# A selective-scan kernel: where the first tile's gate is computed, and which of the products with C run on POOL

### What does this kernel compute?

```python
xs, gate = split(h @ in_w)
xs = silu(causal_depthwise_conv(xs, 4 taps) + conv_b)
Bm, Cm = xs @ xp_w            # 16 states each (layer 3: a 64 wide "low" part too)
dt = softplus(Bm @ dt_w + dt_b)   # layer 3: low @ dt_w
A = -exp(A_log)
# for each time step, channel (256) and state (16):
h = h * exp(dt * A) + dt * B * x
y = sum over states of h * C
out = ((y + D * xs) * silu(gate)) @ out_w
```

### Which lines change?

For tile 0 the matmuls of the gate move on PE from before the loop to behind unit 7 (layer 3) or 5 (layer 2) of tile 0, and its silu on ACT to behind decay 12 of that tile; the convolution of tile 1 no longer waits for that silu. In layer 3 POOL's units in each tile are 0, 2, 4, 5, 7, 9, 11, 13, 15 where they were the even ones; DVE keeps 1, 3, 6, 8, 10, 12, 14. In layer 2 POOL's units stay the same.

```diff
@@ -1401,7 +1401,7 @@
             else sb("hc", [P, RING, SG, TILE])
         hs = sb("hs", [P, 2, SG, TILE])
         yg = sb("yg", [P, 2, TILE])
-        warm = sb("warm", [P, 3 * NT + 2])
+        warm = sb("warm", [P, 3 * NT + 3])
         names = " ".join(f"b_in{s}" for s in range(RING)) + " " + " ".join(f"c_in{s}" for s in range(RING))
         (block, xs_in, xs_fixed, xs_ready, gate_in, sg_ready, bc_in, low_in, bcf_ready, low_ready, dt_in, dt_taken, abs_ready,
          exp_ready, sp_ready, dt_ready, dtx_ready, bc_stored, da_ready, u_ready, made, cleared, h_ready, hc_ready, hp_ready, y_used,
@@ -1419,7 +1419,7 @@
         b_in, c_in = fetched[:RING], fetched[RING:]
         out_bank = 0 if l3 else 1
         NU = NT * UNITS
-        by_pool = [q % (2 if l3 else 4) == 0 for q in range(NU)]
+        by_pool = [q % UNITS in ((0, 2, 4, 5, 7, 9, 11, 13, 15) if l3 else (0, 4, 8, 12)) for q in range(NU)]
         pool_units = [sum(by_pool[:q]) for q in range(NU + 1)]
         dve_units = [q - pool_units[q] for q in range(NU + 1)]
 
@@ -1431,7 +1431,9 @@
         def _(pe):
 
             def conv(a, h):
-                if a:
+                if a == 1:
+                    pe.wait_ge(dt_taken, 2)
+                elif a:
                     pe.wait_ge(sg_ready, 2 * a)
                 for k in range(TAPS):
                     mm = nc.tensor.matmul(ps_w[:, h], wconv[:, k, h * P:(h + 1) * P], padded_tile(hp, k)(a),
@@ -1439,7 +1441,9 @@
                 mm.then_inc(xs_in, 1)
 
             def gate(a, h):
-                pe.wait_ge(dt_taken, 2 * a + 1 + h)
+                pe.wait_ge(dt_taken, 2 * max(a, 1) + 1 + h)
+                if a == 1:
+                    pe.wait_ge(sg_ready, 2)
                 if h == out_bank and a >= 2:
                     pe.wait_ge(x_done, a - 1)
                 nc.tensor.matmul(ps_w[:, h], w["in_w"][:, DI + h * P:DI + (h + 1) * P], padded_tile(hp)(a),
@@ -1495,8 +1499,6 @@
             project(0)
             step_size(0, 0)
             step_size(0, 1)
-            gate(0, 0)
-            gate(0, 1)
             for i in range(NT):
                 more = i + 1 < NT
                 if more:
@@ -1513,6 +1515,9 @@
                     if n == (5 if l3 else 3) and more:
                         step_size(i + 1, 0)
                         step_size(i + 1, 1)
+                    if n == (7 if l3 else 5) and not i:
+                        gate(0, 0)
+                        gate(0, 1)
                     if n == (9 if l3 else 7) and i:
                         project_out(i - 1)
                     if n == (11 if l3 else 10) and more:
@@ -1592,7 +1597,11 @@
                     step_log(a, 0)
                     step_log(a, 1)
                     exp_table(3 * a + 1)
-                if n == 14:
+                if n == 12 and a == 1:
+                    silu_gate(0, 0)
+                    silu_gate(0, 1)
+                    exp_table(3 * NT + 2)
+                if n == 14 and a:
                     silu_gate(a, 0)
                     silu_gate(a, 1)
                     exp_table(3 * a + 2)
```

### What did one profiled run look like?

How to read it: one execution, slowest core, us unless ns; L and a number is a source line. 1 busy time by engine, 2 the same in 40 slices (tenths; PEclk the granted TensorE clock), 3 DMA queues, 4 the chain that set the end, 5 groups by cost and what they waited for, 6 DMA issues and landing times. The chain is left out here.

```text
span 5023.5 us, 46889 instructions
## 1 busy us (share of the span) xinstructions
PE 3834.9 (76%) x13153; PEld 1754.0 (35%) x13216; DVE 3624.8 (72%) x5296; ACT 2528.0 (50%) x3893; POOL 2951.6 (59%) x2248
## 2 busy tenths in 40 slices
PE   4444466999749978878887799998979777777776
PEld 1111122764315643333332455454433222222222
DVE  5999865115447759999997645445543799999998
ACT  3444431325438866666663244445355555555554
POOL 2888555007254459999994311113430788899887
PEclk7777777999869999999998899889989899999998
DMA  1010211212211134444441423321200344344443
GB/s 50 32 44 17 82 34 39 68 56 76 103 53 55 48 118 153 156 156 152 154 159 63 97 40 44 42 38 40 64 13 30 131 137 137 134 137 136 138 136 100
DMA packets 161265, 434.75 MB, mean 87 GB/s; under 512 B 28102, under 2 KB 51336, under 8 KB 160000
## 3 DMA queue, kind: packets, MB, share of 16 engines
q1 hardware_dynamic: 142368, 377.72, 24.7%
q0 software_dynamic: 18656, 54.26, 3.1%
HBM read 363.67 MB, written 68.68 MB: 86 GB/s over the span
## 5 line engine op out<-in xcount | busy, mean ns | idle before, releaser
L1610 ACT ACTIVATE mb_h<-m_dt,m_a_neg 128x512 f32<-128x512 f32 x1024 | 664.8, 681 | 722.3 <-DVE r L1763 332.0
L1474 PE MATMUL mb_y<-r,m_diag_y 128*128 128x512 f32 x1024 | 543.9, 665 | 272.3 <-POOL r L1690 160.9
L1754 DVE TENSOR_TENSOR_SCAN mb_h<-mb_h,m_u 128x1024 f32<-128x1024 f32 x320 | 733.9, 2294 | 10.4
L1711 POOL TENSOR_TENSOR m_u<-m_bsb,m_dtx 128x1024 f32<-128x1024 f32 x256 | 596.0, 2356 | 21.2 <-DVE mb_h L1754 13.7
L1474 PE MATMUL mb_y<-m_hc,w_common 128*128 128x512 f32 x1024 | 492.9, 621 | 148.9 <-DVE m_hc L1763 89.1
L1711 POOL TENSOR_TENSOR m_u<-m_bsb,m_xs 128x1024 f32<-128x1024 f32 x256 | 598.4, 2359 | 0.0
L1754 DVE TENSOR_TENSOR_SCAN m_hs<-mb_h,m_u 128x1024 f32<-128x1024 f32 x192 | 437.4, 2278 | 0.2 <-POOL m_u L1711 0.2
L2227 DVE TENSOR_REDUCE at_mx<-at_ps_s 128x4 f32<-128x512 f32 (+1 forms) x256 | 243.0, 957 | 231.4 <-PE at_ps_s L2041 231.3
L1474 PEld LDWEIGHTS mb_y<-r,m_diag_y 128*128 128x128 f32 x1024 | 194.8, 206 | 616.1 <-POOL r L1690 238.2
L1690 POOL TENSOR_TENSOR r<-m_hs,m_csb 128x1024 f32<-128x1024 f32 x128 | 305.5, 2387 | 119.4 <-DVE m_hs L1754 118.6
L1474 PEld LDWEIGHTS mb_y<-m_hc,w_common 128*128 128x128 f32 x1024 | 190.0, 195 | 444.3 <-issue 191.3
(11 more groups left out here) (502 smaller groups left out, 8620.6 us busy)
## 6 DMA issues: line engine op xcount, KB each, us to landing
m_bsb<-bc_rows SPq DMA_DIRECT2D x256, 512.0 KB, 4.9
m_csb<-bc_rows SPq DMA_DIRECT2D x256, 512.0 KB, 4.0
at_q<-q_parts SPq DMA_DIRECT2D x144, 128.0 KB
x_slots<-d_zeros SPq DMA_DIRECT2D x8, 1024.0 KB, 5.2
kept_x<-r SPq DMA_DIRECT2D x2, 4096.0 KB, 13.4
xg_xg<-x_slots SPq DMA_DIRECT2D x32, 256.0 KB, 2.6
y_slots<-xg_yo POOLq DMA_DIRECT2D x32, 256.0 KB, 2.3
xl_xg<-x_slots SPq DMA_DIRECT2D x32, 256.0 KB, 2.6
```

The source lines that it names most:

```text
L1474: mm = nc.tensor.matmul(ps_y[:, h], weight, hc[:, q % RING, s], start=False, stop=g == GROUPS - 1 and s == SG - 1)
L1610: ins = nc.scalar.activation(ps_h[:, q % 2, s], dt[:, i % 2, h], ACT.Exp, scale=a_neg[:, n:n + 1])
L1711: nc.gpsimd.tensor_tensor(u[:, q % RING], bsb[:, n % RING], dtx[:, i % 2, h].unsqueeze(1).broadcast_to([P, SG, TILE]), ALU.mult).then_inc( ...
L1754: V.tensor_tensor_scan(flat(to), flat(ps_h[:, q % 2]), flat(u[:, q % RING]), 0.0, ALU.mult, ALU.add).then_inc(h_ready, 1)
```

### What were the times without the change?

| what | value |
|---|---|
| median of 3 runs | 5019.86 us (5018.11 to 5021.06) |
| the profiled execution's own time | 5025.1 us |
| its span in the trace | 5023.5 us |
| busy PE / DVE / ACT / POOL | 3834.9 / 3624.8 / 2528.0 / 2951.6 us |
| layer 2's scan in the trace | about 1799 to 2660 us |
| layer 3's scan in the trace | 3896.5 us to the end |
| DVE scans, 128x1024, mean of one | 2278 ns to SBUF, 2294 ns to PSUM |
| product with C, mean of one | DVE 1224 ns, POOL 2387 ns |

### Faster or slower?

Run time stayed within half a per cent, up by 0.34%.

The changed kernel took 5048.51 us (median of 36 runs), the kernel before on the same chips 5030.05 us (36 runs): ratio 1.0034, 95% interval 1.0024 to 1.0045, so about 17 us slower (12 to 23 by the interval). The profiled execution took 5042.8 us, with a span of 5041.2 us, against 5023.5 us before: +17.7 us.

The account below looks back on a forecast made before the run. The prediction took DVE as the limit (66.50 us of work in a 67.96 us tile); +18 over 15 tiles, +1.2, +0.6, -2.4 and +0.5 summed to +18 on 5019.9, so 5038 us, range 5024 to 5048.

Parts of the forecast that it names:

- a step of +18: Whole kernel: +18 us, summed from +18 over 15 tiles, +1.2, +0.6, -2.4 and +0.5.
- DVE is the limit: Steady tile of the last layer: DVE has 66.50 us of work in 67.96, POOL 60.92.
- a product taken from it is worth about 1.15 us a tile: Last layer: one product per tile fewer on DVE, unhindered 16 x 1.15 = 18 us saved.
- POOL takes the ninth product without becoming the limit: Last layer's tile: POOL gains about 2.4 us, then has about 63.3 us and still fits.
- The two blocks on ACT cost about 2.35 us a tile, net +1.2: Last layer: DVE waits about 1.15 us behind decay 10's block, 1.2 behind decay 14's; +18 over 15 tiles.
- The moved gate block stalls tile 0 once more, +1.2: Tile 0: the moved gate block makes one more stall, +1.2 us.
- The start of layer 3 is 2.4 us shorter: Last layer's start: POOL's first product, done at about 3923.2, ends DVE's wait instead of a decay until 3925.61; -2.4 us.
- The start of the third layer (layer 2) changes by under 1 us: Third layer's start: POOL has two more products there; change under 1 us, entered in the sum as +0.5.
- The last tile adds 0.6 us: Last tile: its last product is now on the slower POOL, adding some 0.6 us.

### Why was the prediction right, and where a term was off?

The forecast was 5038 us, a step of +18 on the 5019.86 us that three runs of the kernel before had given. Over 36 runs that kernel took 5030.05 us and the changed one 5048.51: the step of +17 to +18 was met, while as a bare time 5048.51 lies half a microsecond above the stated 5024 to 5048, since the starting value was 10 us too low.

The main cause of the outcome: in layer 3, units 8 and 12 of each tile went back to DVE, so their PSUM banks come free only after DVE's product and no longer at the end of the scan; ACT's decays 10 and 14 wait for these banks, and each has a block of about 4 us with two table loads behind it (the logarithm behind decay 10, the gate's silu behind decay 14). The following decay is late, and DVE, which is the limit, stands 0.81 and 0.93 us in each tile, 27.2 us in all. That outweighs the product taken from it: a tile grew from 67.96 to 68.75 us. It is shown twice: with nine products on POOL chosen so that units 8 and 12 are among them, the tile took 66.88 us instead of 68.75 and the kernel 0.9974 of the kernel before; with the changed kernel's own nine units and only ACT's blocks moved one unit later, the tile took 66.82 us and the kernel 0.9983.

Point by point:

- *DVE is the limit, and a product taken from it is worth about 1.15 us a tile.* Right: once the waits were gone, tiles took 66.82 and 66.88 us where they took 67.96 before, 1.08 to 1.14 less.
- *POOL takes the ninth product without becoming the limit.* Right: it was busy 63.46 us of a tile, where 63.3 had been forecast. With the same load and the blocks on ACT one unit later, tiles took 66.82 us.
- *The two blocks on ACT cost about 2.35 us a tile, net +1.2.* The mechanism was right, the size too high, and most of that excess was an error in adding. From the start of scan 8 the forecast counted 4.8 us to the end of DVE's product, decay 10 (1.3), the block (4.0) and decay 11 (1.3). That makes 11.4 us to `make` 11, where DVE would come at 10.5, so 0.9 us of waiting; but it went on with 11.6 and 1.15. Measured were 11.37 against 10.46: 0.91 us late. The second block made DVE 1.02 us late instead of 1.2 (`make` 15 began 3.22 us after the scan ahead of it, where 2.20 is usual). Net, a tile grew by -1.14 + 0.91 + 1.02 = 0.8 us; the fourteen tiles between the first and the last gained 11.6 us, where 1.2 a tile gives 17.
- *The moved gate block stalls tile 0 once more, +1.2.* Right in kind, near in size: tile 0 took 77.6 us with the whole change and 76.6 with the unit list alone, 1.0 apart (one trace each).
- *The start of layer 3 is 2.4 us shorter.* Right: 2.3 us.
- *The start of the third layer (layer 2) changes by under 1 us.* Wrong: +3.7 us; +2.5 with the gate's move alone. POOL's path to the first scan did stay the limit, so nothing was won: DVE waited 4.10 us for POOL's u there. What the forecast missed is PE. The convolution of tile 1 ran early, PE then stood 8.27 us waiting for POOL's first product, and its next twelve matmuls (the first sums over the states) took 8.34 us where they had taken 5.42. So the projection of tile 1, and ACT's copy behind it, were late, and DVE waited 2.55 us for the decay behind that copy (L1478 sums the states on PE, L1699 is POOL's product with C, L1752 a part of `make`, L1619 `decay`):

```profile
1832.99 8.34 PE L1478 MATMUL mb_y<-m_hc,w_common 128*128 128x512 f32 x12 [8.27 <-POOL m_hc L1699]
```

```profile
1845.02 0.06 DVE L1752 MEMSET mb_h<- 128x4 f32 x1 [2.55 <-ACT mb_h L1619]
```

The other traces bear this out. In the four kernels with the late gate PE stood 8.1 to 9.1 us there, the twelve matmuls took 6.8 to 8.3 us, and layer 2's start 88.6 to 89.8 us. In the two with the early gate PE stood 1.3 and 1.4 us, the matmuls took 5.42 us both times, and the start 86.1 and 86.4 us. Some 1.2 of the 3.7 us lie elsewhere: the first scan began 0.5 us later, and DVE waited 0.91 us more for a decay behind the moved silu, of which 0.2 came back at the next block.

- *The last tile adds 0.6 us.* Too low: the last tile and the end grew by 4.3 us. The last product, now POOL's, takes 2.34 us where DVE took 1.22. PE waited 2.63 us for it, and its last four summing matmuls took 3.10 us instead of 1.98, the four of the output projection (L1488) 3.44 instead of 1.98:

```profile
5026.23 3.10 PE L1478 MATMUL mb_y<-r,m_diag_y 128*128 128x512 f32 x4 [2.63 <-POOL r L1699]
5030.81 3.44 PE L1488 MATMUL mb_w<-m_yg,l_mamba 128*128 128x512 f32 x4 [1.48 <-DVE m_yg L1781]
```

Of the 4.3 us the slow matmuls are 2.6, and these don't follow from the order of the units alone: in the kernel before with only the unit list changed, the same eight matmuls took 1.98 us per four, and the last tile and the end grew by 1.7 us.

The forecast of +18 met a measured +17 to +18 so closely by luck, because errors cancel. All tiles but the last cost 13.5 us where 19.2 had been forecast, layer 2's start and the end about 7 us more than forecast, and the stretch ahead of the change was 2 us shorter by scatter. The direction is no luck: it follows from the two waits of DVE, which came where they had been forecast.

### What carries over to other kernels?

When work moves from one engine to another, ask what each unit's buffer is then waiting for, not only what each engine has to do. Here the number of products on POOL was right, and which ones they were decided between 13 us won and 17 us lost. Where a third engine has a long block in its list, place that block behind the step whose buffer comes free early and ahead of one that waits late anyway; if the pattern of units changes, the place of the blocks has to change with it. Put the slower engine on no product that is the last of all: with POOL on it (three traces), the last tile and the end took 1.7 to 4.3 us longer than before; with DVE on it (two traces besides the one before) between 0.5 us less and 1.1 us more.

### What did the runs show of the hardware?

- A table load on ACT took 1.28 us each time; it began 0.01 us after the activation ahead of it had ended (4308.02 + 1.30 = 4309.32, load at 4309.33), and the activation behind it 0.02 us after its own end (4309.33 + 1.28 = 4310.61, next start 4310.63). The Trainium skill, "ScalarE: Activation LUTs", section "What ACT_TABLE_LOAD costs", gives about 1283 ns for the load, which this trace meets, and about 1380 ns of drain besides, which it does not show. By that page's figure, an estimate, the two drains would have made the block of 3.98 us some 2.8 us longer.
- Matmuls that run earlier can make later ones slower, if PE then stands. In the 12 us of layer 2's start that hold the first sums over the states, the granted clock was 0.67 after and 1.00 before. PE's clock has two levels, 1.2 and 2.4 GHz; a share below 1.00 means that part of the stretch ran at the lower one, and in the first 3 us of these sums it was 0.50 in the kernel after. There PE had stood for 8.27 us just before, in the kernel before for 1.41. The Trainium skill, "TensorE: Matmul & The Clock Gate", section "What's actually happening", has the lower level as the one of an idle engine, and the trace agrees. The stretches, one before and two after:

```profile
1833.00:1845.00 12.00, 10.59 (x25) 4.38 (x24) 10.76 (x11) 8.56 (x13) 12.00 (x6) 1.00 0.51 176
```

```profile
1831.00:1843.00 12.00, 10.01 (x17) 4.35 (x18) 10.25 (x9) 6.71 (x10) 12.00 (x6) 0.67 0.55 176
1833.00:1836.00 3.00, 3.00 (x4) 1.45 (x5) 2.45 (x2) 2.97 (x6) 3.00 (x2) 0.50 0.58 179
```
